# 32-column Gram products, gathers shared with ScalarE, and paired stores and loads in a feature-interaction kernel

## The diff under test

TensorE's products go from 32 of 128 x 100 columns a tile to 128 of 32 x 25 columns a tile: each row's 32 columns are the weights of a product of their own, whose result goes to the 32 PSUM partitions `i*32` to `i*32+31`. The wanted blocks then lie one under the other, and ScalarE moves 128 x 400 elements in one copy, two for a tile, where it made 16 copies of 32 x 200. All transposes of tile u+1 now come before all products of tile u; they go in eight chunks of three or four features through four PSUM buffers, and VectorE gathers the even chunks, ScalarE the odd ones. TensorE's loop body holds the products of two tiles; the transposes, whose row buffer differs, are selected by a condition. SyncE issues two stores and then two loads, in place of one store and one load.

```diff
 # TensorE
-                for j in range(GCHUNK):
-                    q = c * GCHUNK + j
-                    n = NQUAD * NL
-                    at = gram_ps[c % 2][:, j // PER_BANK, (j % PER_BANK) * n:(j % PER_BANK + 1) * n]
-                    last = nc.tensor.matmul(at, emb[:, q, :, :].rearrange("d i f -> d (i f)"), emb[:, q, :, 0:NL], start=True, stop=True)
-                last.then_inc(gram_done[u % 2], 1)
+                for h in range(HALVES):
...
+                    pe.wait_ge(gram_moved[b], START + pair * HALVES + h)
+                    for j in range(PER_BANK):
+                        q = h * PER_BANK + j
+                        for i in range(NQUAD):
+                            at = gram_ps[b][i * QUAD:(i + 1) * QUAD, h, j * NL:(j + 1) * NL]
+                            last = nc.tensor.matmul(at, emb[:, q, i, :], emb[:, q, i, 0:NL], start=True, stop=True)
+                    last.then_inc(gram_done[b], 1)
...
+            with pe.Fori(0, groups) as g:
+                with pe.Fori(0, SLOTS // 2) as s:
+                    for b in range(2):
+                        for k in range(SLOTS // 2):
+                            u = 2 * k + b + 1
+                            with pe.If(s == k):
+                                if u < SLOTS:
+                                    turn(g, u, g * SLOTS + u)
+                                else:
+                                    with pe.If(g < groups - 1):
+                                        turn(g + 1, 0, g * SLOTS + u)
+                        products(b, g * SLOTS + s * 2 + b, g * (SLOTS // 2) + s)
 # VectorE: even chunks, then the block transpose of the tile before
+                for c in range(0, CHUNKS, 2):
...
+                    nc.vector.tensor_copy(dst, src).then_inc(gathered[c % TBANKS], 1)
 # ScalarE: odd chunks, then the two moves of the tile before
+                for c in range(1, CHUNKS, 2):
...
+                    nc.scalar.copy(dst, src).then_inc(gathered[c % TBANKS], 1)
+            def move(g, u):
+                for h in range(HALVES):
...
+                    src = gram_ps[u % 2][:, h, 0:PER_BANK * NL].rearrange("g (q f) -> g q f", q=PER_BANK)
+                    dst = gram[u % 2][:, :, h * PER_BANK:(h + 1) * PER_BANK].rearrange("g f q -> g q f")
+                    nc.scalar.copy(dst, src).then_inc(gram_moved[u % 2], 1)
 # SyncE
-                for u in range(SLOTS):
+                for v in range(0, SLOTS, 2):
-                    sp.wait_ge(packed[u % 2], START + earlier(g, u) + 1)
-                    sp.dma_start(out_t[g * SLOTS + u][:, 0:row_w], row_buf[:, u, :]).then_inc(stored[u], 16)
-                    if not (first and u + AHEAD < SLOTS or last and u + AHEAD >= SLOTS):
-                        load(g, u + AHEAD)
+                    for u in (v, v + 1):
+                        sp.wait_ge(packed[u % 2], START + earlier(g, u) + 1)
+                        sp.dma_start(out_t[g * SLOTS + u][:, 0:row_w], row_buf[:, u, :]).then_inc(stored[u], 16)
+                    for u in (v, v + 1):
+                        if not (first and u + AHEAD < SLOTS or last and u + AHEAD >= SLOTS):
+                            load(g, u + AHEAD)
```

More of the change, by code:

```diff
@@ L28 @@
 AHEAD = 6
-TCHUNK = 8
-GCHUNK = 8
 BANK = 512
+CHUNKS = 8
 def interactions_kernel(nc, sparse, dense, out):
@@ L46, in interactions_kernel @@
     first_pair = [f * NL - f * (f - 1) // 2 for f in range(NL)]
[L47 to L51, removed]
+    edges = [(NF * c + CHUNKS - 1) // CHUNKS for c in range(CHUNKS + 1)]
+    chunks = [(edges[c], edges[c + 1] - edges[c]) for c in range(CHUNKS)]
+    TBANKS = 4
+    USES = CHUNKS // TBANKS
+    HALVES = 2
+    PER_BANK = QUAD // HALVES
+    assert max(n for _, n in chunks) * P <= BANK and PER_BANK * NL <= BANK
     sparse_t = sparse.rearrange("(t p) n -> t p n", p=P)
@@ L60, in sb, with ps @@
             return ctx.enter_context(nc.sbuf_tensor(name, shape, F32))
-        def ps(name):
-            return ctx.enter_context(nc.psum_tensor(name, [P, 2, BANK], F32))
+        def ps(name, banks):
+            return ctx.enter_context(nc.psum_tensor(name, [P, banks, BANK], F32))
         def sem(name):
@@ L72, in interactions_kernel @@
         ident = sb("ident", [P, P])
-        turned_ps = [ps(f"turned_ps{i}") for i in range(2)]
-        gram_ps = [ps(f"gram_ps{i}") for i in range(2)]
+        turned_ps = [ps(f"turned_ps{i}", 1) for i in range(TBANKS)]
+        gram_ps = [ps(f"gram_ps{i}", HALVES) for i in range(2)]
         loaded = [sem(f"loaded{k}") for k in range(SLOTS)]
@@ L84, in interactions_kernel @@
         turned = sem("turned")
-        gathered = [sem(f"gathered{i}") for i in range(2)]
+        gathered = [sem(f"gathered{i}") for i in range(TBANKS)]
         gram_done = [sem(f"gram_done{i}") for i in range(2)]
@@ L99, in earlier, with chunk_views @@
             return g * (SLOTS // 2) + u // 2
+        def chunk_views(u, c):
+            f0, nf = chunks[c]
+            dst = emb_t[u % 2][:, :, :, f0:f0 + nf].rearrange("d q i f -> d i q f")
+            src = turned_ps[c % TBANKS][:, 0, :].rearrange(
+                "d (a i q) -> d i q a", a=BANK // P, i=NQUAD)[:, :, :, 0:nf]
+            return dst, src
         @block.sync
@@ L159, in group, with turn @@
[L159 to L166, removed]
+            def turn(g, u, tile):
+                pe.wait_ge(loaded[u], 16 * (g + 1))
+                for c in range(CHUNKS):
+                    f0, nf = chunks[c]
+                    pe.wait_ge(gathered[c % TBANKS], START + tile * USES + c // TBANKS)
+                    for j in range(nf):
+                        f = f0 + j
+                        at = turned_ps[c % TBANKS][:, 0, j * P:(j + 1) * P]
+                        last = nc.tensor.transpose(at, row_buf[:, u, f * D:(f + 1) * D], ident[:, :])
+                    last.then_inc(turned, 1)
@@ new lines, in products @@
+            def products(b, tile, pair):
+                emb = emb_t[b]
+                for h in range(HALVES):
+                    if h == 0:
+                        for k in range(TBANKS):
+                            pe.wait_ge(gathered[k], START + (tile + 1) * USES)
+                    pe.wait_ge(gram_moved[b], START + pair * HALVES + h)
[5 more added lines that the diff above has]
+                    last.then_inc(gram_done[b], 1)
@@ L170, in _, with gather @@
             pe.wait_ge(ident_ready, 1)
[L171 to L175, removed]
+            turn(0, 0, 0)
+            with pe.Fori(0, groups) as g:
[10 more added lines that the diff above has]
+                        products(b, g * SLOTS + s * 2 + b, g * (SLOTS // 2) + s)
         @block.vector
         def _(dve):
[L179 to L187, removed]
+            def gather(g, u):
+                g, u = g + u // SLOTS, u % SLOTS
+                for c in range(0, CHUNKS, 2):
+                    if c == 0:
+                        dve.wait_ge(gram_done[u % 2], START + earlier(g, u) * HALVES)
+                    dve.wait_ge(turned, (g * SLOTS + u) * CHUNKS + (c + 1))
+                    dst, src = chunk_views(u, c)
+                    nc.vector.tensor_copy(dst, src).then_inc(gathered[c % TBANKS], 1)
             def turn_blocks(g, u):
-                for b in range(2):
-                    dve.wait_ge(gram_moved[b], START + (g * SLOTS + (u + 1)) * (GC // 2))
+                dve.wait_ge(gram_moved[u % 2], START + 1 + (earlier(g, u) + 1) * HALVES)
                 dve.wait_ge(packed[u % 2], START + earlier(g, u))
@@ L199, in group @@
                     if not (last and u == SLOTS - 1):
-                        for c in range(TC):
-                            gather(g + (u + 1) // SLOTS, (u + 1) % SLOTS, c)
+                        gather(g, u + 1)
                     turn_blocks(g, u)
             for i in range(2):
-                dve.sem_inc(gathered[i], START)
+                dve.sem_inc(gathered[2 * i], START)
                 dve.sem_inc(gram_read[i], START)
@@ L208, in _ @@
             dve.wait_ge(zeroed, 2)
-            for c in range(TC):
-                gather(0, 0, c)
+            gather(0, 0)
             with dve.Fori(0, groups - 1) as g:
@@ L216, in _, with gather @@
         def _(act):
-            for i in range(2):
[L218 to L233, removed]
+            def gather(g, u):
+                g, u = g + u // SLOTS, u % SLOTS
+                for c in range(1, CHUNKS, 2):
+                    if c == 1:
+                        act.wait_ge(gram_done[u % 2], START + earlier(g, u) * HALVES)
+                    act.wait_ge(turned, (g * SLOTS + u) * CHUNKS + (c + 1))
+                    dst, src = chunk_views(u, c)
+                    nc.scalar.copy(dst, src).then_inc(gathered[c % TBANKS], 1)
@@ new lines, in move @@
+            def move(g, u):
+                for h in range(HALVES):
+                    act.wait_ge(gram_done[u % 2], START + earlier(g, u) * HALVES + (h + 1))
+                    if h == 0:
```

(16 more changed lines are left out.)

## What the kernel has to compute

```python
emb = sparse_features.reshape(B, 26, 128)
gram = jnp.einsum('bfd,bgd->bfg', emb, emb)
interactions = gram[:, _IU, _JU]            # 325 pairs, f < g
return jnp.concatenate([sparse_features, interactions, dense_features], axis=1)
# (16384, 3328 + 325 + 128) float32
```

## The kernel as it stood

| | before |
|---|---|
| time, median of three runs | 1303.07 us |
| span of the profiled execution | 1301.8 us |
| TensorE matmul busy | 1275.4 us, 98% |
| ScalarE busy | 1048.4 us, 81% |
| VectorE busy | 629.1 us, 48% |
| GpSimd busy | 438.8 us, 34% |
| HBM traffic | 226.49 MB read, 247.79 MB written |

### One profiled run, no edit

The page is one execution under the profiler, slowest core; times in us unless marked ns, Lnnn a source line. Parts: engine busy times, 40 slices in busy tenths (PEclk is TensorE's granted clock), DMA queues, the critical chain, the costliest instruction groups (busy, mean ns, idle before and its releaser), DMA issues.

```text
span 1301.8 us, 31898 instructions
## 1 busy us (share of the span) xinstructions
PE 1275.4 (98%) x11520; PEld 1269.9 (98%) x11520; DVE 629.1 (48%) x642; ACT 1048.4 (81%) x2064; POOL 438.8 (34%) x3206
## 2 busy tenths in 40 slices
PE   7999999999999999999999999999999999999994
PEld 7999999999999999999999999999999999999994
DVE  4445545544544454455445445544554455455441
ACT  4888888888888888888888888888888888888884
POOL 1333333333333343333333333333333333333333
PEclk9999999999999999999999999999999999999997
DMA  9799999999999999999999999999999999999965
GB/s 394 291 356 377 359 354 382 364 374 359 363 372 365 369 366 367 366 360 375 365 367 364 361 383 353 376 364 351 380 361 376 358 366 369 365 371 364 371 259 189
DMA packets 53520, 466.13 MB, mean 358 GB/s; under 512 B 4352, under 2 KB 20736, under 8 KB 20736
## 3 DMA queue, kind: packets, MB, share of 16 engines
q1 hardware_dynamic: 53504, 465.91, 93.5%
HBM read 226.49 MB, written 247.79 MB: 364 GB/s over the span
## 4 chain that ended last, share of the span: by engine, by line
PE 97%; DMA 1%; ACT 1%; POOL 0%; DVE 0%; issue 0%; ACTq 0%; POOLq 0%; DVEq 0%
PE gram_ps L156 69%; PE turned_ps L141 28%; DMA row_buf<-sparse_dram 1%; ACT gram L232 1%; POOL row_buf L252 0%; DVE emb_t L187 0%; DVE gram_rows L195 0%; ACTq L58 0%; POOLq L58 0%; ACTq L219 0%; DVEq L194 0%; POOLq L249 0%
## 5 line engine op out<-in xcount | busy, mean ns | idle before, releaser
L232 ACT COPY gram<-gram_ps 32x200 f32<-32x200 f32 x2048 | 1027.9, 502 | 211.7 <-PE gram_ps L156 188.6
L156 PE MATMUL gram_ps<-emb_t 128*128 128x100 f32 x8192 | 989.5, 272 | 0.4 <-ACT gram L232 0.4
L156 PEld LDWEIGHTS gram_ps<-emb_t 128*128 128x128 f32 x8192 | 954.8, 192 | 5.3 <-ACT gram L232 4.1
L252 POOL COPY row_buf<-gram_rows 128x25 f32<-128x25 f32 (+24 forms) x3200 | 438.1, 202 | 850.1 <-DVE gram_rows L195 850.1
L187 DVE COPY emb_t<-turned_ps 128x1024 f32<-128x1024 f32 (+1 forms) x512 | 507.8, 1011 | 196.8 <-PE turned_ps L141 196.8
L141 PE MATMUL turned_ps<-ident,row_buf 128*128 128x128 f32 x3328 | 448.2, 273 | 8.9 <-DMA row_buf<-sparse_dram 7.9
L141 PEld LDWEIGHTS turned_ps<-ident,row_buf 128*128 128x128 f32 x3328 | 382.1, 145 | 9.2 <-issue 7.8
L195 DVE STREAM_TRANSPOSE gram_rows<-gram 128x800 f32<-128x800 f32 x128 | 129.5, 1012 | 460.6 <-ACT gram L232 460.6
L232 ACT ACT_TABLE_LOAD x16 | 20.5, 1283 | 26.6 <-PE gram_ps L156 26.6
L207 DVE MEMSET emb_t<- 128x768 f32 x2 | 1.4, 698 | 1.3 <-PEq L265 1.2
L242 POOL TENSOR_SCALAR_AFFINE_SELECT ident<-ident 128x128 f32<-128x128 f32 x1 | 0.3, 293 | 1.8 <-DVE emb_t L207 1.8
## 6 DMA issues: line engine op xcount, KB each, us to landing
out_dram<-row_buf SPq DMA_DIRECT2D x128, 1826.5 KB, 6.8
row_buf<-sparse_dram SPq DMA_DIRECT2D x128, 1664.0 KB, 10.4
out_dram<-dense_dram SPq DMA_DIRECT2D x16, 512.0 KB, 13.0
```

The costliest lines, as they stand in the source:

```text
L156: last = nc.tensor.matmul(at, emb[:, q, :, :].rearrange("d i f -> d (i f)"), emb[:, q, :, 0:NL], start=True, stop=True)
L232: last = nc.scalar.copy(dst, src)
L252: last = nc.gpsimd.tensor_copy(row_buf[:, u, at:at + NL - f], gram_rows[u % 2][:, f, f + 1:NF])
```

## Timing with the edit

New time over old: 1.0233, so slower.

The kernel after takes 1333.57 us (median of four runs, 1331.89 to 1335.11) beside 1302.95 us of the kernel before on the same chip: a ratio of 1.0233, 95% interval 1.0218 to 1.0247, so 31 us slower. TensorE got much faster and the kernel did not.

The account below looks back on a forecast made before the run. The transfers were to become the limit: 1217 us at about 97.5% busy is 1248 us, with TensorE below at 3.6 + 3.9 = 7.5 us a tile, 960 us. Forecast 1250 us, range 1225 to 1405.

Parts of the forecast that it names:

- The pace of the products: TensorE's products: 256 records a tile, one every 14 ns or so if column groups work side by side, 3.6 us.
- the counter-case: TensorE's weight loads go one after another: products keep 7.0 us, 10.9 us a tile, 1400 us; slower had chance 0.35.
- The transposes' stall: TensorE's transposes wait for gathers behind VectorE's block transpose and ScalarE's last move: 3.9 us a tile instead of 2.8.
- The floor of the transfers: Transfer queue: 1217 us of transfer time, from its 93.5% busy share before, taken as the least the kernel needs.
- The pairs: SyncE's order of two stores, then two loads: put at nothing.

## Afterwards

### Why the prediction was wrong

The prediction said 1250 us, faster; the kernel took 1333.57 us, 31 us slower than before. The mechanism on TensorE was right, and the limit passed to the transfers as forecast. The step that failed is the price of the order of issue: "Pairing stores and loads I put at nothing." **The paired order is the main cause: with one store and one load put back and all else of the change kept, the kernel took 1210.92 us, so the pairs cost 122.7 us, and the rest of the change gains 92 us.** In the kernel before the same pairs cost nothing (1303.39 us beside 1303.59), because TensorE had 9.9 us of its own work for every tile, more than any transfer made it wait. That 1333.57 us lies between 1225 and 1405 us, the bounds stated, is luck: the upper one stood for weight loads that go one after another, which they do not.

Point by point:

- **The pace of the products.** It was judged, by no row, that records of 32 weight columns would pass every 14 ns if the column groups work side by side, 3.6 us a tile. They pass every 9.4 ns, 2.40 us for 256. This also settles the counter-case, in which weight loads go one after another at 0.86 ns a column and the time is 1400 us: that price would be 27 ns a record. The Trainium skill says, on the page "TensorEngine Tiling (Array Packing)" under "Key Properties", that different tiles of the array can load weights and multiply in parallel; the 9.4 ns here agree with it.
- **The transposes' stall.** From the end of the products to the end of the next transposes 3.9 us were forecast, where 2.8 of work would do. The transposes that do not follow an idle stretch take 3.1 to 3.5 us with about 1 us of idle ahead, 4.2 to 4.5 us together; those that do take 4.4 to 5.6 us, at a mean granted clock of 0.52 to 0.66 in the five looked at. ScalarE's move was 0.87 us where 0.75 was said, and VectorE's gather of 384 elements 0.58 where 0.56 was. These terms were near enough, and none of them is the limit.
- **The floor of the transfers.** 1217 us were taken from the queue's share before (93.5% of 1301.8 us) as time that the transfers need. With single order the same packets took 95.8% of 1208.0 us, 1157 us. So a busy share of one schedule is not a floor for another: a packet of 14612 bytes (one row of a store) took 637 ns on average in the kernel before and 564 ns with single order, and the sum shrank by 60 us. This term was too high, so that with the pairs left out the kernel, at 1210.92 us, is faster than the 1250 us and the range's lower end.
- **The pairs.** They were priced as a mere reordering of the same bytes. What they do is shift the load of tile v+6 behind the store of tile v+1, and so behind the load of v+2, because TensorE does the last transposes of the next tile ahead of the last products of this one; that holds for both kernels, chunk by chunk before and as whole blocks after. One turn of this loop is 27.4 us of landing and 13.5 us of computing, 40.9 us for four tiles, 10.2 a tile against the 9.4 in the run with single order.

How the 123 us split is only partly shown. With the pairs kept and the products put ahead of the next transposes, so that a store no longer needs the next tile's load, the kernel took 1278.45 us, 55 us less. But a look-ahead of five tiles with single order, which has a loop of four tiles and no pair, took 1220.97 us, only 10 us more than with six. The count of tiles does little by itself; the late landing has to come with it.

The landing is where the kernels differ. Each transfer raises its semaphore in 16 steps, and the kept traces have the time of each. The table gives, for loads, the median time from issue to the fifteenth and to the sixteenth step, and for a store issued behind a load the median time from the load's last step to its own (semaphores of which a step is missing in the trace are left out; a dash where the queue is all but empty between the two, or a piece of the dense copy stands there):

| kernel | time, us | load: 15th step, us | load: 16th step, us | store's last step behind the load's, us |
|---|---|---|---|---|
| before | 1303 | 10.3 | 10.4 | – |
| after, single order | 1211 | 15.5 | 21.6 | 4.81 |
| after, single order, five tiles ahead | 1221 | 16.7 | 23.3 | 4.85 |
| after, products first | 1278 | 15.9 | 27.1 | 5.78 |
| after | 1334 | 14.1 | 26.7 | 5.80 |
| after, dense copy on a second queue | 1359 | 11.2 | 29.1 | 5.89 |
| after, products first, dense copy split into four | 1364 | 7.1 | 30.8 | – |
| after, products first, dense copy on a second queue | 1404 | 8.3 | 31.7 | 5.81 |

In the kernel before all 16 steps come together, and TensorE's pace decides. In the kernel after fifteen steps of a load come sooner than with single order, and one lags a median of 10.9 us behind them (5.8 us with single order). From 57 us on there is no moment when every issued transfer has landed, and wherever the steps are complete a transfer is issued before the last step of the one before it. So the engine that is last has work queued all the time, while the others run dry: in the gap after the dense copy the DMA share is 6.1%, one engine of sixteen. The reading that fits these steps is that the kernel goes at the pace of the slowest transfer engine. With single order the last engine's share of a store takes 4.8 us, in the kernel after 5.8 us, and its share of a load about 4.0 us in both; 0.99 us a tile over 128 tiles is 127 us (an estimate from these medians), near the 123 us that the pairs cost. With products first the second store of a pair is quicker, 5.35 us where it was 5.85. That the last step is always the same engine's is not shown, as the steps carry no engine's name, and no run changed that engine's load by itself.

Two things stay open: why one engine lags at all, and why its share of a store takes longer with pairs. What the store held behind the dense copy costs is open too. It is held for up to 21.9 us and stands on the chain of the kernel that took 1278 us; but with the hold taken away by a second queue for the dense copy the kernel after took 1358.51 us, and with the copy split into four and products first 1364.12 us, and both edits made the landings later still. In the split kernel the in-order queue makes another loop: a store's landing of about 38 us, a load that waits for it, and the next two stores behind that load.

### What to carry to other kernels

When a faster engine is about to hand the limit to the transfers, follow one buffer round its loop (load, computing, store, next load) and count how many tiles lie in it: the time of a tile is at least the loop's time over that count, and an order of issue that cost nothing while an engine was the limit can cost it a tenth. Try each part of a change of several parts by itself, above all the one that looks free: here it hid a kernel of 1211 us. And count the landing time as part of the schedule: here a load's grew from 10.4 to 26.7 us. A transfer has landed only with its slowest engine, so look at the last of its semaphore's steps apart from the others before concluding that the engines are idle or full.

### What the runs showed of the hardware

- A float32 product of 32 weight columns and 25 moving columns, cycling over the four column groups, passes in 18.8 ns (two records of 9.4 ns), at a granted clock of 1.00; one of 128 x 100 took 220 ns.
- The issue of a transfer can block the queue. It took 0.36 us as a rule in the kernel after, and 14 to 22 us for the store behind a copy of 1024 rows of 512 bytes; with products first and that copy split into four, a store's took 3.4 us at most.
- A second queue was no help and some harm: with the dense copies on ScalarE's queue, paired order, the kernel was 25 us slower, and 125 us slower with products first; stores landed after a median of 37.8 us in the latter, where it was 31.8.
- Of the 16 steps of a load's semaphore the last came a median of 0.1 us behind the fifteenth in the kernel before, 5.8 us with single order, 10.9 us in the kernel after and 23.9 us with products first and a second queue. In the gaps a single transfer engine was busy (6.1% from 516 to 524 us). The Trainium skill says, on the page "DMA: Bandwidth & Descriptors" under "Latency and other measured facts", that two of the engines are usually slower in traces, with the descriptor rings of transfers that GpSimd issues as its best guess at the cause. The traces here don't tell engines apart; they show one step late, not two, and GpSimd issued no transfer.
